# 155 tiles instead of 156 in the routed feed-forward part: five rounds of a hardware loop and eleven tiles written out

**Profile.** How to read it: one execution, slowest core, us unless ns; L and a number is a source line. 1 busy time by engine, 2 the same in 40 slices (tenths; PEclk the granted TensorE clock), 3 DMA queues, 4 the chain that set the end, 5 groups by cost and what they waited for, 6 DMA issues and landing times.

```text
span 731.3 us, 27133 instructions
## 1 busy us (share of the span) xinstructions
PE 642.1 (88%) x9273; PEld 602.5 (82%) x9273; DVE 571.5 (78%) x1792; ACT 521.0 (71%) x1076; POOL 416.4 (57%) x515
## 2 busy tenths in 40 slices
PE   1858434998999997999969799999999999999994
PEld 1635134798999996998969799999999999999994
DVE  5697961898766689879978998888877887788774
ACT  3863564667666657566867778888888888888883
POOL 4177761136755433468778678886655545555562
PEclk9977557899999999999999999999999999999997
DMA  9994499756576955886867756896844344645420
GB/s 263 261 237 179 155 331 256 228 154 198 141 191 190 165 160 136 204 206 168 233 189 214 221 174 178 286 367 227 303 137 129 112 132 132 223 132 159 109 84 13
DMA packets 107371, 138.52 MB, mean 189 GB/s; under 512 B 26321, under 2 KB 82649, under 8 KB 107025
## 3 DMA queue, kind: packets, MB, share of 16 engines
q1 hardware_dynamic: 88896, 114.18, 53.0%
q0 software_dynamic: 16000, 21.33, 11.0%
q10 hardware_dynamic: 2384, 1.86, 1.0%
HBM read 206.52 MB, written 32.75 MB: 327 GB/s over the span
## 4 chain that ended last, share of the span: by engine, by line
PE 67%; DVE 13%; POOL 8%; issue 5%; DMA 3%; ACT 1%; SPq 1%; POOLq 0%; DVEq 0%; ACTq 0%
PE bank L1163 9%; PE bank L1162 8%; PE bank L1164 8%; PE bank L1178 8%; PE bank L1179 8%; PE bank L1177 8%; POOL pay_rows L627 7%; PE bank L995 4%; PE bank L983 3%; DVE split_w L1655 2%; PE bank L1072 2%; DVE stat L1288 2%; PE bank L1173 2%; PE bank L970 2%; PE bank L1006 2%
## 5 line engine op out<-in xcount | busy, mean ns | idle before, releaser
L666 POOL DMA_INDIRECT out<-pay x156 | 173.1, 1109 | 185.3 <-DVE pay L1650 105.8
L847 ACT ACTIVATE pay<-bank 128x512 f32<-128x512 f32 x312 | 187.4, 601 | 107.9 <-PE bank L1164 105.4
L1655 DVE SCALAR_TENSOR_TENSOR split_w<-pay,split_w 128x512 f16<-128x512 f32 x312 | 215.4, 697 | 56.3 <-ACT split_w L852 55.6
L852 ACT ACTIVATE split_w<-pay 128x512 f16<-128x512 f32 x312 | 194.5, 624 | 0.0
L627 POOL DMA_INDIRECT pay_rows<-pay,slot x128 | 133.1, 1040 | 44.7 <-issue 35.4
L1162 PE MATMUL bank<-pay,stage 128*128 128x128 f16 x728 | 134.5, 220 | 1.2 <-DVE split_w L1655 1.2
L1163 PE MATMUL bank<-pay,stage 128*128 128x128 f16 x728 | 134.8, 223 | 0.0
L1164 PE MATMUL bank<-pay,stage 128*128 128x128 f16 x728 | 134.1, 219 | 0.0
L1178 PE MATMUL bank<-stage,split_w 128*128 128x128 f16 x728 | 131.3, 219 | 0.0
L1179 PE MATMUL bank<-stage,split_w 128*128 128x128 f16 x728 | 131.3, 219 | 0.0
L1177 PE MATMUL bank<-stage,split_w 128*128 128x128 f16 x728 | 131.2, 219 | 0.0
(11 more groups left out here) (227 smaller groups left out, 1649.4 us busy)
## 6 DMA issues: line engine op xcount, KB each, us to landing
stage<-w_blocks SPq DMA_DIRECT2D x182, 544.0 KB
split_w<-w_blocks SPq DMA_DIRECT2D x130, 544.0 KB
pay<-pay_rows SPq DMA_DIRECT2D x158, 66.5 KB
w_blocks<-split_w SPq DMA_DIRECT2D x8, 512.0 KB
out<-pay POOLq DMA_INDIRECT x156
stage<-in_L_ffn_W SPq DMA_DIRECT2D x1, 2048.0 KB
stage<-in_L_ffn_W SPq DMA_DIRECT2D x4, 512.0 KB, 10.5
pay_rows<-pay,slot POOLq DMA_INDIRECT x128, 3.4
```

The source lines that it names most:

```text
L666: nc.gpsimd.indirect_dma_start(out=out_rows, out_offset=bass.IndirectOffsetOnAxis(ap=prow[s][:, TOKEN:TOKEN + 1].bitcast(I32), axis=0), in ...
L847: nc.scalar.activation(hid[v % 4], hid_bank[v % 3][:, :], ACT.Gelu, scale=1.0 / S4096).then_inc(gelu_ready, 1)
L852: nc.scalar.activation(hh[v % 4], hid[v % 4], ACT.Copy, scale=S64).then_inc(high_ready, 1)
L1655: V.scalar_tensor_tensor(out=hl[v % 4], in0=hid[v % 4], scalar=S64, in1=hh[v % 4], op0=ALU.mult, op1=ALU.subtract).then_inc(split_ready, 1)
```

**Timings so far.**

- median of 3 runs: 733.77 us (733.03 to 734.2)
- the profiled execution's own time: 733.07 us
- its span: 731.3 us
- PE busy in the span: 642.1 us (88%)
- DVE busy: 571.5 us (78%)
- ACT busy: 521.0 us (71%)
- POOL busy: 416.4 us (57%)
- granted TensorE clock, mean: 0.946

**Task.**

```python
x = x + gnn(layernorm(x), adj, ...)
x = x + ffn(layernorm(x), ...)

# ffn: N = 16384 tokens, D = 128, E = 8 experts, H = 512
logits = xt @ Wr + br
top_p, top_idx = top_k(softmax(logits), 2)
weights = top_p / top_p.sum(-1)
xe = xn[None] * ln_g[:, None] + ln_b[:, None]
h = gelu(einsum('end,edh->enh', xe, W1) + b1)
y = einsum('enh,ehd->end', h, W2) + b2
out = sum over the two chosen experts of weights * y
```

**Patch.** The number of tiles becomes RUN = 155. The loop of each engine runs five rounds instead of six, and the other LAST = 11 tiles follow, written out. The drain behind them starts at RUN instead of TILES. GpSimd's four last scatters each wait first for the scatter six tiles before the one that they issue. The table of steps keeps its size.

```diff
+RUN = B * N // 128 + PAIRS - 1
+LAST = RUN % RING
...
-            with sp.Fori(PHASE // RING, TILES // RING) as i:
+            def feed(i, s):
+                place, a, b, new_a, new_b = load_step(i * RING + (s + AHEAD))
+                load_row(place, (s + AHEAD) % RING, i + (s + AHEAD) // RING)
+                sp.wait_ge(e_ready, i * UNITS + (2 * s - 5))
+                load_weights(a, b, new_a, new_b, s % SLOTS)
+
+            with sp.Fori(PHASE // RING, RUN // RING) as i:
                 for s in range(RING):
...
+                    feed(i, s)
+            for s in range(LAST):
+                feed(RUN // RING, s)
             for s in range(RING):
-                sp.wait_ge(out_tile[s], TILES // RING * 16)
+                sp.wait_ge(out_tile[s], len(range(s, RUN, RING)) * 16)
...
-            with pool.Fori(PHASE // RING, TILES // RING) as i:
+            with pool.Fori(PHASE // RING, RUN // RING) as i:
...
-            for t in range(TILES, TILES + 4):
+            for t in range(RUN - LAST, RUN):
+                prepare(t % RING + AHEAD, t // RING, t - 1)
+                scatter((t - 4) % RING, 2 * t + 1)
+            for t in range(RUN, RUN + 4):
+                pool.wait_ge(out_tile[(t - 4 - SLOTS) % RING], 16 * ((t - 4 - SLOTS) // RING + 1))
                 scatter((t - 4) % RING, 2 * t + 1)
...
-            with act.Fori(PHASE // RING, TILES // RING) as i:
+            with act.Fori(PHASE // RING, RUN // RING) as i:
...
-            high(2 * TILES - 1, 2 * TILES + 1)
+            for u in range(2 * (RUN - LAST), 2 * RUN):
+                gelu(u, u + 1)
+                high(u - 1, u + 1)
+                if u % 2 == 0:
+                    take_x(u // 2 + 1, u // 2 + 2)
+            high(2 * RUN - 1, 2 * RUN + 1)
...
-            with pe.Fori(PHASE // RING, TILES // RING) as i:
+            with pe.Fori(PHASE // RING, RUN // RING) as i:
...
-            for u in range(2 * TILES, 2 * TILES + 2 * BACK):
+            for u in range(2 * (RUN - LAST), 2 * RUN):
+                if u % 2 == 0:
+                    pe.wait_ge(xT_taken, u + 1)
+                    turn(u // 2 + 1, u // 2 + 2)
+                pe.wait_ge(split_ready, u + 1)
+                pe.wait_ge(gelu_ready, u - 1)
+                first_layer(u, u + 1, u // (2 * SLOTS) + 1)
+                second_layer(u - 2 * BACK, u + 1)
+            for u in range(2 * RUN, 2 * RUN + 2 * BACK):
                 pe.wait_ge(split_ready, u + 1)
                 second_layer(u - 2 * BACK, u + 1)
...
-            with dve.Fori(PHASE // RING, TILES // RING) as i:
+            with dve.Fori(PHASE // RING, RUN // RING) as i:
...
-            for u in range(2 * TILES, 2 * TILES + 5):
+            for u in range(2 * (RUN - LAST), 2 * RUN + 5):
                 t = u // 2
                 dve.wait_ge(e_ready, u + 1)
                 if u % 2 == 0:
                     combine_a(t - 3)
+                    if t < RUN:
+                        dve.wait_ge(xt_ready, t + 1)
+                        split_high(t + AHEAD, t + AHEAD + 1)
                     combine_b(t - 3, u + 1)
-                if u < 2 * TILES + 2:
+                    if t < RUN:
+                        split_low(t + AHEAD, t + AHEAD + 1)
+                if u < 2 * RUN + 2:
                     low_part(u - 2, u + 1)
```

**After the run.** Change in run time: -0.48%.

The changed kernel took 731.36 us (median of 9 runs, 729.79 to 733.47) beside 734.2 us before (9 runs, 732.4 to 738.43). The two medians differ by 2.84 us, a quotient of 0.9961; the ratio estimated from all the runs is 0.9952, with a 95% interval of 0.9933 to 0.9971: faster by 0.3 to 0.7%, and one tile's 2.92 us (0.40%) lies inside. The profiled execution took 731.36 us, its span is 729.6 us.

The account below looks back on a forecast made before the run. TensorE was taken as the bound in the loop of the last 72 tiles; 733.77 - 2.92 (one tile) + 0.1 (loop exit) = 730.95 us, predicted as 731.0 us, range 729.9 to 732.7.

Parts of the forecast that it names:

- Its main term: Loop of the last 72 tiles: one whole tile goes from TensorE's path to the end, 70.03 / 24 = 2.918 us.
- its base of 733.77 us: Whole kernel before the change: the time from which 2.92 us was taken and to which 0.1 us was added.
- The exit from the loop: Where the loop passes into written-out code: about 0.1 us may go there; straight code itself gets no price.
- the strongest way to lose the gain: At the loop's exit TensorE starves while new code is fetched: 3.47 us idle, 734.3 us; slower by over 0.2%: chance 0.05.
- The jumps back: Windows 510 to 540 and 660 to 690 us hold jumps to the loop's head; no TensorE time is lost there.
- The tail: Behind the last tile: two final scatters and the close stay; the last scatter follows its last matmul by the same steps.
- GpSimd's added waits: At GpSimd's scatters: the added wait is for scatters six tiles back, about 17 us old, so it is free.
- TensorE as busy without a break in the loop: Loop of the last 72 tiles: TensorE is busy all 30.00 us of windows 510 to 540 and 660 to 690.

**Why the prediction was right, and where it was not.**

**The cause.** The kernel is faster because TensorE, which is never idle from tile 90 (the seventh of the loop) to the last, has one tile less to do. A tile's start is that of the two transposes at its head. A tile of 52 matmuls is 2.918 us of TensorE at the full granted clock (1.00), and from tile 90 on nothing else changed: before, 65 tiles took 189.66 us from the start of tile 90 to that of the last; after, 64 took 186.74; the tail behind the last start was 16.01 and 15.96 us. That it is the tile and not the form was shown by experiment. With 156 tiles in the new form (five rounds and twelve tiles written out) the kernel took 735.01 us, ratio to before 1.0008 (0.9986 to 1.003), and 189.66 us for the same 65 tiles. With 154 tiles it took 727.62 us, ratio 0.9908 (0.9875 to 0.994), and 183.82 us for 63.

**The sum.** The prediction took one tile as 70.03 / 24 = 2.918 us from the distance of the transposes, set it whole on the path to the end, and said 731.0 us in a range of 729.9 to 732.7. Measured were 731.36 us, and a ratio of 0.9952 (0.9933 to 0.9971) where the prediction's is 731.0 / 733.77 = 0.9962. Its main term was right because it read the price from the spacing of one recurring instruction in the stage concerned, not from busy shares of the whole span. That the time came within 0.4 us is in part luck: its base of 733.77 us was the median of three runs, nine gave 734.2, and the nine of the changed kernel spread over 3.7 us.

**The exit from the loop.** The prediction allowed 0.1 us there, and named 3.5 us as the strongest way to lose the gain. The trace shows no loss: tiles 143, the last of the loop, and 144, the first behind it, start 2.92 us apart in the changed kernel (681.54 and 684.46 us), though nine packets were moved on the instruction queues between 680 and 715 us. The 0.1 us was wrong, and too small to matter. The Trainium skill, page "Runtime: NRT & Kernel Launch", section "Instruction fetch mechanics", says that the sequencer fetches the next page of instructions while it executes the current one, and that the cost of crossing into the next block is mostly hidden. The trace agrees: fetching shows in the queue and not on TensorE. With all 71 tiles behind the first 84 written out, the 64 tiles from the start of tile 90 to that of the last still took 186.74 us; in the six tiles before them that kernel lost 0.65 us, and whether its code had a part in that stays open.

**The jumps back.** The prediction said that its two windows, 510 to 540 and 660 to 690 us, hold jumps back. That step was careless: the loop begins at 508.12 us and a round is 12 x 2.918 = 35.01 us, so the jumps lie near 543, 578, 613, 648 and 683 us, and the first window has none. The claim itself stands, by the second window and by the equal spacing of tiles over all of them. From 505 to 540 us, around the loop's first round, nine packets (0.11 MB) were moved on the instruction queues; from 540 to 680 us, over four jumps, there was not one, in the kernel before and in the changed one. The same page of the Trainium skill, in the same section, says that a taken branch stalls for a fetch when its target is outside the current window of two pages. No such stall shows here: tiles stay 2.918 us apart over the jumps.

**The tail.** The prediction let the tail stay as it was, and took GpSimd's added waits as free since they ask for scatters six tiles back. Both held: from the last tile's start to the end of the span the tail was 16.01 us and is 15.96, and the last scatter starts 8.04 us behind the last tile's start (721.68 - 713.64) where it was 8.06.

**What it left out: the weights.** The prediction took TensorE as busy without a break in the loop, and in the profiled pair that missed 1.00 us: the spans differ by 1.7 us, not 2.9, mainly as TensorE waited for weights near 518 and again near 521 us and the first six tiles of the loop took 18.51 us for 17.51. It is not tied to the new form: it happens in code that did not change; the kernel with 154 tiles, in the same form, lost 0.11 us there, the one with 156 nothing, and one with 144 tiles and nothing written out behind the loop 1.08. These are single profiles, and why the weights were late was not tested. A single pair of profiles would have made the gain look like 0.23%; nine runs a side, and the cut at tile 90, give the 0.4%.

**What to carry to other kernels.**

Where one engine runs without a break up to the end, a unit of work dropped at the end is worth its spacing in the trace, here the same 2.918 us in looped and in written-out code; read the spacing from the starts of one instruction that occurs once a unit. If a bound on the work (here 155) is no multiple of the loop's length, the remainder can be written out behind the loop at no cost that these runs could measure. To compare two profiles for an effect smaller than their scatter, cut both at the start of the same unit of work and difference the pieces: pieces that the change cannot touch then show their own noise.

**What the runs showed of the hardware.**

Undisturbed, TensorE's timing repeats to the hundredth: 65 tiles in 189.66 us in two different programs. What differs between profiles lies mostly ahead of that: in the six kernels' profiles tile 84, the first behind the part with the routing, started between 506.85 and 509.07 us, and the six tiles from it took 17.50 to 18.59 us. That is about 3 us; the 23 runs of one kernel spread over 731.83 to 740.14 us, and the slowest of them were not profiled.

Those six tiles run where the DMA engines are busy nearly all the time. The busy time by stretch of the changed kernel, which waited for weights there:

```profile
505.00:515.00 10.00, 10.00 (x182) 10.00 (x180) 8.05 (x22) 8.58 (x17) 5.54 (x8) 1.00 0.95 328
515.00:525.00 10.00, 9.31 (x165) 9.02 (x162) 7.19 (x19) 7.54 (x16) 4.61 (x5) 1.00 1.03 360
```

and of the kernel before, which did not wait:

```profile
505.00:515.00 10.00, 10.00 (x182) 10.00 (x180) 7.89 (x23) 8.37 (x18) 5.73 (x8) 1.00 0.97 334
515.00:525.00 10.00, 10.00 (x182) 10.00 (x180) 7.92 (x22) 8.77 (x18) 6.15 (x7) 1.00 1.01 366
```

With nearly the same DMA share (0.95 and 1.03 beside 0.97 and 1.01) and nearly the same rate (328 and 360 GB/s beside 334 and 366), weights came late in one execution and not in the other. And one more thing stays unexplained: with 144 tiles the closing of the program behind the last scatter took 9.3 us instead of 7.0.
